# Four dense node stages with whole-row maps and re-divided engine work, and a layer-3 edge stage with resident node attributes and ScalarE square roots

### What is the reference?

```python
h = jnp.maximum(_layernorm(x, axis=-1), 0.0)     # mean and variance of each row, then relu
x = x + layer(h, edge_index, edge attributes, weights)   # layers 0, 1 and 3 read x as well as h
```

```python
# layer 1, every node
out_s = agg_s @ W_out_s + skip_s;  fs = silu(out_s[:, :64]);  gate = sigmoid(out_s[:, 64:96])
# layer 3: three attributes of each node, node_attr (a), node_crystal_attr (c), sym_mask (m)
x1  = (h * a) @ W_l1_a + (h * c) @ W_l1_c            # read by the edges at edge_src
agg = segment_sum(edge_feat(x1[edge_src]), edge_dst)
out = C_S * ((h*a) @ W_sc_a + (h*c) @ W_sc_c) + C_X * ((agg*a) @ W_l2_a + (agg*c) @ W_l2_c) * m @ W_l3
```

### What was edited?

In the dense stages `H` becomes four whole rows, mapped by four ScalarE instructions instead of six; the scalars of two rows are turned by two half-height matmuls with the identity instead of one joint transpose, and d2 stores `H` with one DMA instead of three. d2 and e3 take the root on ScalarE, two tiles at a time. In d2 and d3 the copy `HvT` moves from ScalarE to VectorE; in d3 the first product `A1` moves from VectorE to ScalarE and the residual is added by GpSimd. In d0 the rows of indices are no longer loaded as broadcasts: GpSimd makes a diagonal of them, TensorE spreads it with a matrix of ones. e0 loads all indices into `IX`, in eleven parts; d1 gathers the node attributes of all edges into `ATT` with GpSimd's indirect DMA; e3 reads them there and drops its two attribute gathers per tile.

```diff
@@ build
+        IX = outer.enter_context(nc.sbuf_tensor("IX", [P, 2, tiles, 2], I32))
+        ATT = outer.enter_context(nc.sbuf_tensor("ATT", [P, 2, tiles, 3], F32))
@@ dense_phase
-            MAP = STATS + 2
-            TURN, MUL, STORE = MAP + 1, MAP + 2, MAP + 3
+            MAP = STATS + (3 if kind == 2 else 2)
+            TURN, MUL, STORE = MAP + 1, MAP + 2, MAP + (4 if kind == 0 else 3)
-                H = sb("H", [P, NB, 2, 2 * D])
+                H = sb("H", [P, NB, G, D])
@@ SyncE
-                                rows = rows_of(h2, t).rearrange("p (k q) c -> p k q c", k=2)
-                                sp.dma_start(rows[:, :, 0, S:D], H[0:n, b, :, 0:96]).then_inc(stored[b], 16)
-                                sp.dma_start(rows[:, :, 0, 0:S], H[0:n, b, :, 96:D]).then_inc(stored[b], 16)
-                                sp.dma_start(rows[:, :, 1, :], H[0:n, b, :, D:2 * D]).then_inc(stored[b], 16)
+                                sp.dma_start(rows_of(h2, t), H[0:n, b, :, :]).then_inc(stored[b], 16)
...
-                            for a in range(2):
-                                sp.dma_start(row[0:n, b, a, 0:n], idx2T[a:a + 1, bass.ds(t.n * P, n)].broadcast_to([n, n]))\
-                                  .then_inc(index_in[b], 16)
@@ ScalarE
-                            for p in range(2):
-                                norm.map(t, H[0:n, b, p, 0:96], src[0:n, b, 2 * p, S:D], 2 * p)
-                                norm.map(t, H[0:n, b, p, 96:D], src[0:n, b, 2 * p, 0:S], 2 * p)
-                                ins = norm.map(t, H[0:n, b, p, D:2 * D], src[0:n, b, 2 * p + 1, :], 2 * p + 1)
+                            for q in range(G):
+                                ins = norm.map(t, H[0:n, b, q, :], src[0:n, b, q, :], q)
...
+                            if kind < 2:
+                                nc.scalar.copy(HvT[:, b, 0:G * t.rows], psV[0:96, b, 0:G * t.rows]).then_inc(v_out, 1)
...
+                        t = tile(MUL) if kind == 3 else None
...
+                                for q in (2 * p, 2 * p + 1):
+                                    ins = nc.scalar.activation(A1[0:n, b % 2, q, :], psO[0:n, q, 0:D], ACT.Copy, scale=NA[0:n, b, q, 0:1])
+                                ins.then_inc(part_a, 1)
+                        for t in pair(tile(STATS + 1)) if kind == 2 else []:
+                            norm.root(act, t)
@@ TensorE
-                            for p in range(2):
-                                tr = nc.tensor.transpose(psS[:, b % 2, p * n:(p + 1) * n], H[0:n, b, p, 96:224], ident[0:n, 0:n])
+                            for q in range(G):
+                                half, p = slice(S * (q % 2), S * (q % 2) + S), q // 2
+                                tr = nc.tensor.matmul(psS[half, b % 2, p * n:(p + 1) * n], H[0:n, b, q, 0:S], ident[0:n, 0:n], start=True, stop=True)
+                            if kind == 0:
+                                pe.wait_ge(ix["spread"], t.n + 1)
+                                for a in range(2):
+                                    tr = nc.tensor.matmul(psS[0:n, b % 2, 2 * P + a * P:2 * P + a * P + n], ones[0:n, 0:n], diag[0:n, b % 2, a, 0:n],
+                                                          start=True, stop=True)
@@ GpSimd
+                if kind == 1:
...
+                        for k in range(tiles):
+                            n = P if k < full_tiles else last_edges
+                            for a in (SRC, DST):
+                                pool.indirect_dma_start(out=ATT[0:n, a, k, :], out_offset=None, in_=nattr,
+                                                        in_offset=bass.IndirectOffsetOnAxis(ap=IX[0:n, a, k, a:a + 1], axis=0)).then_inc(att_in, 16)
+                        pool.wait_ge(att_in, 32 * tiles)
...
+                                nc.gpsimd.tensor_tensor(Y[0:n, b, :, :], Y[0:n, b, :, :], XT[0:n, b, :, :], ALU.add).then_inc(summed, 1)
@@ VectorE
-                                for q in (2 * p, 2 * p + 1):
-                                    ins = nc.vector.scalar_tensor_tensor(A1[0:n, b % 2, q, :], psO[0:n, q, 0:D], NA[0:n, b, q, 0:1],
-                                                                         XT[0:n, b, q, :], ALU.mult, ALU.add)
-                                ins.then_inc(part_a, 1)
...
-                                norm.widen(dve, tr)
...
-                                for at in range(2 * G, NEWTON + 1):
-                                    norm.newton(dve, tr, at)
-                                norm.newton_shifts(dve, tr)
...
+                        if tm and kind >= 2:
...
+                            nc.vector.tensor_copy(HvT[:, b, 0:G * tm.rows], psV[0:96, b, 0:G * tm.rows]).then_inc(v_out, 1)
...
+                        if tr:
+                            norm.scales(dve, tr)
@@ layer3_edges
-                            gather(pool, NA[0:n, b, :], nattr, e.index[0:n, b, SRC:SRC + 1]).then_inc(na_in[b], 16)
...
-                            gather(pool, ND[0:n, b, :], nattr, e.uniq[0:n, b, DST:DST + 1]).then_inc(nd_in[b], 16)
...
+                    nc.vector.tensor_copy(AA[:, :, 0:2], ATT[:, 0, :, 0:2]).then_inc(attributes, 1)
+                    nc.vector.tensor_tensor(AA[:, :, 2:4], ATT[:, 1, :, 0:2], repeat(ATT[:, 1, :, 2], 2, 2), ALU.mult).then_inc(attributes, 1)
...
-                        if tn:
-                            norm.widen(dve, tn)
-                        root_steps(tn, 0)
...
-                        if tn:
-                            norm.newton_shifts(dve, tn)
+                        t = tile(SCALES)
+                        if t:
+                            norm.scales(dve, t)
...
+                        t = tile(ROOT)
+                        if t and t.slot % 2 == 1:
+                            norm.root(act, Tile(t.n - 1, t.slot - 1, t.turn, P))
+                            norm.root(act, t)
@@ layer0_edges
+                        for held, tab, done in ((EV, ea[:, EA3:EA64], ev_in), (IX[:, SRC, :, :], idx2, ix_in), (IX[:, DST, :, :], unique, ix_in)):
+                            sp.dma_start(held[:, lo:hi, :], tab[lo * P:hi * P, :].rearrange("(t p) c -> p t c", p=P)).then_inc(done, 16)
```

More of the change, by code:

```diff
@@ L358, in dense_phase, with pair @@
                 pair_used = sem(f"{tag}_pair_used")
+                if kind == 1:
+                    att_set, att_in = sem("att_set"), sem("att_in")
                 if kind >= 2:
                     gates, gated, residual_ready, part_a = (sem(f"{tag}_{n}") for n in ("gates", "gated", "residual_ready", "part_a"))
+                def pair(t):
+                    if t and t.slot % 2 == 1:
+                        return [Tile(t.n - 1, t.slot - 1, t.turn, P), t]
+                    return [t] if t and isinstance(t.n, int) and t.n == groups - 1 else []
                 block = ph.enter_context(nc.Block())
@@ L442, in step @@
                             src = X2 if kind == 2 else X
-                            for p in range(2):
-                                norm.map(t, H[0:n, b, p, 0:96], src[0:n, b, 2 * p, S:D], 2 * p)
-                                norm.map(t, H[0:n, b, p, 96:D], src[0:n, b, 2 * p, 0:S], 2 * p)
-                                ins = norm.map(t, H[0:n, b, p, D:2 * D], src[0:n, b, 2 * p + 1, :], 2 * p + 1)
+                            for q in range(G):
+                                ins = norm.map(t, H[0:n, b, q, :], src[0:n, b, q, :], q)
                             ins.then_inc(norm.done, 1)
[L448 to L452, removed]
+                        if kind != 2:
+                            t = tile(STATS + 1)
+                            if t:
+                                norm.root(act, t)
+                        t = tile(1) if kind == 2 else None
+                        if t:
                             n, b = t.rows, t.slot
@@ L465, in step @@
                                 act.wait_ge(product, (t.n - 1) * (2 if kind == 3 else 1))
-                            nc.scalar.copy(HvT[:, b, 0:G * t.rows], psV[0:96, b, 0:G * t.rows]).then_inc(v_out, 1)
-                            nc.scalar.copy(HsT[:, b, 0:2 * t.rows], psS[:, b, 0:2 * t.rows]).then_inc(s_out, 1)
+                            if kind < 2:
+                                nc.scalar.copy(HvT[:, b, 0:G * t.rows], psV[0:96, b, 0:G * t.rows]).then_inc(v_out, 1)
+                            if kind == 0:
+                                if positive(t.n - 1):
+                                    act.wait_ge(ix["compared"], t.n - 1)
+                                if t.rows == P:
+                                    nc.scalar.copy(HsT[:, b, :], psS[:, b, :]).then_inc(s_out, 1)
+                                else:
+                                    nc.scalar.copy(HsT[0:t.rows, b, 2 * P:4 * P].rearrange("p (a q) -> p a q", a=2)[:, :, 0:t.rows],
+                                                   psS[0:t.rows, b, 2 * P:4 * P].rearrange("p (a q) -> p a q", a=2)[:, :, 0:t.rows])
```

(113 more changed lines are left out.)

119 lines of the change are left out of this document (28 added, 91 removed).

### What did one profiled run look like?

One profiled execution on the slowest core, in us unless ns is written; L12 is line 12 of the kernel. 1 busy time (PEld: TensorE's weight loads), 2 busy tenths in 40 slices (PEclk: granted clock), 3 DMA queues, 4 the chain that ended last, 5 costly groups with the idle time before them and its releaser, 6 DMA issues. The chain is left out here.

```text
span 5399.0 us, 116506 instructions
## 1 busy us (share of the span) xinstructions
PE 4005.7 (74%) x29310; PEld 3537.5 (66%) x29310; DVE 4300.8 (80%) x13362; ACT 2793.8 (52%) x8236; POOL 3115.4 (58%) x2653
## 2 busy tenths in 40 slices
PE   4765888888888888877878755676788477775776
PEld 4664667677777776766677754666787466674665
DVE  6886999999999999987776648999533387776998
ACT  5775555555555555548975535666322133334666
POOL 1112888888888888860025546666455477773232
PEclk8786898888888888889998976656777588777899
DMA  7997111111111111106643336777444233335555
GB/s 204 204 201 154 34 39 31 38 32 38 31 35 35 35 35 35 24 9 204 224 129 63 64 42 226 244 243 244 84 56 54 33 42 43 43 39 158 195 194 174
DMA packets 671979, 541.37 MB, mean 100 GB/s; under 512 B 355764, under 2 KB 526076, under 8 KB 671406
## 3 DMA queue, kind: packets, MB, share of 16 engines
q1 hardware_dynamic: 585630, 463.38, 30.8%
q0 software_dynamic: 86032, 73.97, 9.5%
HBM read 291.83 MB, written 245.21 MB: 99 GB/s over the span
## 5 line engine op out<-in xcount | busy, mean ns | idle before, releaser
L309 ACT ACTIVATE d_H<-d_X,d_shift,d_rstd 128x96 f32<-128x96 f32 (+2 forms) x2352 | 905.4, 463 | 526.3 <-DVE d_shift L304 524.7
L490 PE MATMUL d_psV<-K,d_H 128*96 128x128 f32 (+1 forms) x1568 | 308.7, 330 | 605.4 <-ACT d_H L309 604.1
L699 POOL DMA_INDIRECT e_X<-x,e_index x392 | 440.9, 1125 | 492.3 <-DMA e_index<-idx 366.3
L1652 ACT COPY e_OT<-e_psZ 128x512 f32<-128x512 f32 (+1 forms) x980 | 535.1, 582 | 244.1 <-PE e_psZ L1764 235.5
L1872 DVE TENSOR_TENSOR e_prod<-e_T,e_ak 128x2048 f32<-128x2048 f32 x294 | 654.4, 2281 | 4.7 <-issue 4.4
L1895 DVE TENSOR_REDUCE e_R<-e_prod 128x32 f32<-128x2048 f32 x294 | 653.1, 2278 | 0.0
L490 PEld LDWEIGHTS d_psV<-K,d_H 128*96 128x96 f32 (+1 forms) x1568 | 186.6, 147 | 689.2 <-ACT d_H L309 548.6
L1630 POOL TENSOR_TENSOR e_outer_v<-e_ak 128x1024 f32<-128x1024 f32 x294 | 607.8, 2467 | 0.7 <-PE e_psZ L1764 0.7
L1607 POOL TENSOR_TENSOR e_outer_p<-e_XA 128x1024 f32<-128x1024 f32 x294 | 570.0, 1967 | 7.4 <-PE e_psZ L1764 5.6
L250 DVE BATCH_NORM_STATS2 d_bn<-d_X 128x6 f32<-128x160 f32 (+1 forms) x1568 | 414.9, 313 | 145.1 <-POOL d_X L562 64.0
L1777 PE MATMUL e_psU<-e_OT,W 128*64 128x128 f32 x7840 | 457.9, 277 | 0.5 <-ACT e_OT L1652 0.5
(11 more groups left out here) (233 smaller groups left out, 11322.6 us busy)
## 6 DMA issues: line engine op xcount, KB each, us to landing
d_X<-x SPq DMA_DIRECT2D x388, 320.0 KB, 6.3
x<-d_Y SPq DMA_DIRECT2D x194, 320.0 KB, 7.9
p<-d_Y SPq DMA_DIRECT2D x97, 384.0 KB
d_Pt<-p SPq DMA_DIRECT2D x97, 384.0 KB
t<-e_zero SPq DMA_DIRECT2D x97, 320.0 KB
d_T<-t SPq DMA_DIRECT2D x97, 320.0 KB
out<-d_Y SPq DMA_DIRECT2D x97, 320.0 KB
e_EQ<-same SPq DMA_DIRECT2D x388, 64.0 KB
```

What stands on the lines that cost most here:

```text
L309: return nc.scalar.activation(out_ap, in_ap, ACT.Relu, bias=self.shift[0:n, b, q:q + 1], scale=self.rstd[0:n, b, q:q + 1])
L490: nc.tensor.transpose(psV[0:96, b % 2, q * n:(q + 1) * n], H[0:n, b, q // 2, at:at + 96], ident[0:n, 0:n])
L699: return pool.indirect_dma_start(out=out_ap, out_offset=None, in_=tab, in_offset=bass.IndirectOffsetOnAxis(ap=index, axis=0))
L1652: nc.scalar.copy(OT[:, t.slot % 2, h, :, 0:n], psZ[:, (h + 1) % 2, :].rearrange("p (c q) -> p c q", c=4)[:, :, 0:n]).then_inc(q["half_out" ...
```

### How fast was the old version?

| | before |
|---|---|
| median of 3 runs | 5410.95 us (5404.62 to 5413.91) |
| profiled execution, its own time | 5400.72 us |
| span of the profile | 5399.0 us |
| TensorE matmul (PE) busy | 4005.7 us (74%) |
| VectorE (DVE) busy | 4300.8 us (80%) |
| ScalarE (ACT) busy | 2793.8 us (52%) |
| GpSimd (POOL) busy | 3115.4 us (58%) |
| hardware DMA queue | 463.38 MB |
| software DMA queue (GpSimd) | 73.97 MB, 86,032 packets |

### What did the forecast say?

The prediction took each touched stage as bound by its own limit, mostly its busiest engine; d2 -115, e3 -130, d3 -60, d1 -45 and d0 -15 summed to 365 us less, 5045 us, range 4950 to 5170.

### What happened to the run time?

Change in run time: +3.0%.

The changed kernel takes 5574.92 us (median of 4 runs, 5565.64 to 5583.17) against 5412.43 us before (4 runs beside it): ratio 1.0302, 95% interval 1.0281 to 1.0323, slower by about 162 us. The forecast was 5045 us, 4950 to 5170.

The account below looks back on a forecast made before the run.

Parts of the forecast that it names:

- four products leave VectorE, one copy comes in: 0.65 us a tile: In d3, bound by VectorE (41.2 of 45 us): four products of 377 ns leave, a copy joins; 60 us less.
- VectorE at 38 of 45 with little less to do: In d0, DMA engines full and VectorE at 38 of 45 us with little less to do: 15 us less.
- e3, forecast -130: In e3, bound by GpSimd issuing four indirect DMAs a tile: without two gathers, 4.3 us a tile, 130 us less.
- The row that was read for e1: Profile row for e1: two indirect DMAs a tile, 21 in a window, at 4.1 us; e3 should near that pace.
- d2, forecast -115: In d2, bound by VectorE: root steps leave, a copy joins; 4.4 us a tile, 115 us less over 98 tiles.
- d1, forecast -45: In d1, bound by ScalarE: two of nine instructions go, TensorE is next; 0.45 us a tile, 45 us less.
- The forecast's 3.7 us for VectorE: In d2, VectorE falls to about 3.7 us a tile after losing root steps and gaining a 0.65 us copy.
- The way to end slower that was named: In d2 and e3, table reloads of some 4 us a tile bind ScalarE over 6.5 us: about 5470 us; slower 0.03.

### Why was the prediction wrong?

It forecast 365 us less, and 162 us more were measured. It took each stage as bound by its busiest engine and priced what leaves or joins that engine. That held for e3, about for d2, and failed in the two stages where the change made new waits: d3 (the node part of layer 3), whose old division of work, put back alone, makes the kernel 273 us faster than the changed one, and d0 (the node part of layer 0), where one read put back by a step makes it 131 us faster. With both put back it took 5176.49 us, 233 less than before.

**d3, forecast -60, measured +270: the main cause.** The step that failed is "four products leave VectorE, one copy comes in: 0.65 us a tile". VectorE's busy share fell, from 164.3 to 110.3 of 180 us, but not its busy time a tile: 4.6 us before (164.3 / 180 x 5.05 us a step) and 4.8 after (x 7.83), as a stall counts as busy. And the moved work was strung into one step: VectorE's copy, TensorE's products, ScalarE's product, VectorE's sum, each waiting for the one before, with only one set of result banks. Every delay then counts in full, and GpSimd's new addition of the residual, which the forecast did not price at all, brought one. It starts when the last sum is done, just when VectorE computes the shift for the next maps (minus the mean of each row times its scale, four columns). That instruction reads two tensors from SBUF and stood still until the addition ended, 1.51 us against 0.175 with the addition cut to one column (VectorE's busy time a tile was then 3.5 us). The Trainium skill ("SBUF — State Buffer", section "Who interferes with whom") says: "A DVE instruction with two SBUF inputs contends with a GpSimd instruction that reads SBUF". The trace agrees, with 1.508 against 0.175 us. The trace of the kernel before held the sign: the same instruction took 0.594 us in the mean in d3, where GpSimd adds beside it, and 0.162 in d0.

The longer round also left TensorE idle in every step (2.55 us before the first product in the step looked at), and its granted clock, a mean over its two levels of 2.4 and 1.2 GHz, was 0.73 of the higher from 5000 to 5180 us, against 0.91 before; the products in the round grew with it, from 326 ns in a step at clock 1.00 to 528 in the next one at 0.60. Steps of the changed kernel at clock 1.00 took 6.36 us, its mean step 7.83, a step before 5.05. So of the 2.8 us that a step lost, about 1.3 are the stall and 1.5 the clock, 127 and 143 us over the stage.

With the addition cut to one column d3 took 505.6 us instead of 759.6, so stall and clock together cost 254 us; what is left is the round itself, which used up the expected gain (430 us forecast, 505.6 measured). With the shift written as four instructions with one SBUF tensor each, and all work in place, d3 took 620.7 us. With the copy back on ScalarE, the first product and the residual back on VectorE and no second addition, d3 took 492.5 us and the kernel 5301.98.

That the clock fell because of the stall is read from the two going together in this round: granted 0.73 with a shift of 1.51 us and TensorE waiting 2.5 us a step for VectorE's copy, 0.82 with 0.58 and 1.8, 0.96 with 0.175 and 1.6. The stall alone does not set the clock: with only the copy back on ScalarE the shift still took 1.52 us, TensorE's wait was split in two (about 1.0 and 0.8 us a step), and the clock was 0.87. No run changed the clock and left all else as it was.

**d0, forecast -15, measured +111.** The step that failed is "VectorE at 38 of 45 with little less to do". It counted work and overlooked a lag: the indices of the edges are now first read one step behind their load instead of two. A slot of the rows' ring comes free only when VectorE has added a tile, so a tile's loads go out at the end of one step and were now read at the start of the step after next, and the index load stands in the queue behind the rows' load and a store of 320 KB each. An index load issued at 276.02 us was read at 282.44, after VectorE had waited 2.80 us. With the read one step later d0 took 416.0 us, 21 less than before and near the forecast, and the kernel 5444.16, a gain of 131 us. The broadcast loads of the rows' indices, whose removal was meant to help, had already cost VectorE little: it waited 36 us in 350 for the rows and the broadcasts together.

**e3, forecast -130, measured -135.5: right, and the traces fit the stated reason.** GpSimd issues two indirect DMAs a tile instead of four. Before, it was busy 284.6 of 360 us in e3 and nearly all of the idle time between was put down to issuing; after, the stage runs at 4.1 us a tile (401.9 over 97), its row gathers take 387.1 us from the first to the last against 388.0 in e1, and GpSimd waits 92 of 300 us for its previous accumulating DMA to land. The row that was read for e1 gives about 4.3 us a tile (21 DMAs in 45 us, two a tile), not 4.1. No run took the two gathers away without the root steps.

**d2, forecast -115, measured -69.9; d1, forecast -45, measured -14.1: mechanism right, size off.** In d2 the root steps left VectorE, but the tile takes 4.8 us (467.6 over 97) and not 4.4. The forecast's 3.7 us for VectorE does not follow from its own terms (5.4 less 2.5 to 3.5, plus 0.65, is 2.6 to 3.6); measured were 3.4. No engine is above 38 of 45 us in its steady windows, the DMA engines are at 0.75 to 0.83, TensorE's granted clock is 0.66 to 0.77, and waits go round among VectorE, GpSimd and ScalarE; which of them sets the pace was not tried. In d1 ScalarE fell from 44.6 to 39 of 45 us, and TensorE became the fullest at 41.3 as forecast, but it had gained work that the forecast left out: the half-height turns by ordinary matmuls are eight TensorE instructions a tile where two transposes were, 0.66 us against 0.38 by the timelines of d3 at full clock. The 196 gathers of attributes ran for 247 us on GpSimd (215 forecast) and ended before the stage did. With d3's division and d0's read put back the kernel, at 5176.49 us, is still 131 above the forecast of 5045: of their forecast gains d3 then lacks 63 us, d2 42 and d1 32.

**The way to end slower that was named did not happen.** Tables are reloaded once a tile in d2 and e3, but at 1.283 us each, not 4, and ScalarE is at most 41.2 of 45 us busy in any window of the two. Even with 4 us a tile e3 would not have come to over 6.5 us by its row: ScalarE was busy 14.4 of 45 us there, 1.8 us a tile, and 4 more make 5.8.

### What carries over to other kernels?

When work moves between engines, draw the round that one tile makes in one step and count how many engine-to-engine waits the new order puts in it; busy shares only bound the stage from below. For each new GpSimd instruction look at what VectorE does at that moment: here an instruction with two SBUF tensors waited for GpSimd's addition to end (1.51 us), and four with a per-partition scalar in the place of the second tensor did not (0.58 us). When a read moves to an earlier step of a pipeline, compare the time from the load's issue to the read with what loads in that queue need to land; here an index load was read 6.4 us after its issue, and VectorE had waited for it.

### What did the runs show of the hardware that was not expected?

A four-column VectorE instruction took 1.508 us beside GpSimd's 1.53 us addition, and 0.16 us in d0; the same result by four per-partition-scalar instructions took 0.58 us beside that addition. VectorE's copy out of PSUM (0.68 us) and its statistics (four in 0.99 us), with one SBUF tensor or none, ran beside GpSimd's other addition without a delay.

Which of the two engines begins first decides, and the kernel before shows it already. In d0 an instruction on two columns with two SBUF tensors (`uniq`) runs beside a GpSimd instruction of 0.73 us. Where it began first it took 0.16 us, 27 times in the stage; where GpSimd began first it took about 0.71 us and ended with GpSimd's, 69 times:

```profile
273.55 0.16 DVE L652 TENSOR_TENSOR d_uniq<-d_moved,d_col 128x2 int32<-128x2 f32 x1
273.60 0.73 POOL L536 TENSOR_TENSOR d_early<-d_eq,K 128x256 f32<-128x256 f32 x1 [5.86 <-DVE d_eq L641]
...
277.23 0.72 POOL L536 TENSOR_TENSOR d_early<-d_eq,K 128x256 f32<-128x256 f32 x1 [2.90 <-DVE d_eq L641]
...
277.26 0.71 DVE L652 TENSOR_TENSOR d_uniq<-d_moved,d_col 128x2 int32<-128x2 f32 x1
```

The stall cost about twice its length: shortening the shift by 1.33 us a step took 2.62 us off the step, and TensorE's granted clock rose from 0.73 to 0.96 as its wait for VectorE's copy shrank from 2.5 to 1.6 us a step. The clock also rose in d0, where removing a wait for a load took it from 0.80 to 0.98 (100 to 450 us; 0.93 in the kernel with both put back).
